# Taking the power of the node degrees in four slices instead of one piece

### What is the reference?

```python
x = x + _L0_gnn_ref(_layernorm(x, axis=-1), edge_index, ...)   # first stage prepares this: x @ W_l, x @ W_r
x = x + _L0_ffn_ref(_layernorm(x, axis=-1)[None], ...)[0]
x = x + _L1_gnn_ref(_layernorm(x, axis=-1), edge_index, W, b)  # uses dis
x = x + _L1_ffn_ref(_layernorm(x, axis=-1)[None], ...)[0]

def _L1_gnn_ref(x, edge_index, W, b):
    ...
    deg = jax.ops.segment_sum(jnp.ones(row.shape[0], dtype=x.dtype), row, num_segments=n)
    dis = jax.lax.rsqrt(deg)
    norm = dis[row] * dis[col]
    h = x @ W.T + b
    out = jax.ops.segment_sum(norm[:, None] * h[row], col, num_segments=n)
    return jax.nn.relu(out)
```

### What was edited?

The power is taken in four instructions of 20, 20, 20 and 19 columns, in POOL's turns 75, 76, 77 and 78, each behind the product of its turn. The arithmetic is the same. The last wait of POOL counts four instructions instead of one.

```diff
                 def degrees(t):
-                    if t == NT - 1:
+                    q = t - (NT - 4)
+                    if q >= 0:
+                        part = slice(20 * q, min(20 * q + 20, NT))
                         pool.wait_ge(h_deg, 2)
-                        pool.tensor_tensor(dis[:], deg1[:], mhalf[:], ALU.pow).then_inc(a_dis, 1)
+                        pool.tensor_tensor(dis[:, part], deg1[:, part], mhalf[:, part], ALU.pow).then_inc(a_dis, 1)
 
                 tiles_in_turn(NT, ((0, root), (3, att_mul), (0, degrees)))
                 pool.wait_ge(a_sc, NT)
-                pool.wait_ge(a_dis, 1)
+                pool.wait_ge(a_dis, 4)
```

### Where does the old version spend its time?

One profiled execution on the slowest core, in us unless ns is written; L12 is line 12 of the kernel. 1 busy time (PEld: TensorE's weight loads), 2 busy tenths in 40 slices (PEclk: granted clock), 3 DMA queues, 4 the chain that ended last, 5 costly groups with the idle time before them and its releaser, 6 DMA issues. The chain is left out here.

```text
span 2733.6 us, 43338 instructions
## 1 busy us (share of the span) xinstructions
PE 2118.0 (77%) x11528; PEld 1261.1 (46%) x11554; DVE 1837.2 (67%) x5188; ACT 988.2 (36%) x2224; POOL 1794.8 (66%) x2144
## 2 busy tenths in 40 slices
PE   8999999957787738999978969999998377774000
PEld 3444444435565526665644426666665244452000
DVE  4776776645555569999951116777777388886675
ACT  1111111115555515777773425555555122220000
POOL 3555555567777458887737755777777667664776
PEclk9999999978999959999999989999999599997555
DMA  5755555548999746888749976666664599996999
GB/s 198 232 190 178 191 184 182 193 147 271 307 314 312 258 154 193 256 260 262 238 180 324 409 285 211 214 220 215 212 214 138 179 342 371 366 338 242 371 383 360
DMA packets 331876, 689.90 MB, mean 252 GB/s; under 512 B 48217, under 2 KB 55347, under 8 KB 331505
## 3 DMA queue, kind: packets, MB, share of 16 engines
q1 hardware_dynamic: 220088, 404.15, 42.7%
q0 software_dynamic: 76720, 218.39, 24.5%
q10 hardware_dynamic: 34825, 64.59, 6.4%
HBM read 416.71 MB, written 287.44 MB: 258 GB/s over the span
## 5 line engine op out<-in xcount | busy, mean ns | idle before, releaser
L2122 POOL DMA_INDIRECT xg<-n_rows,ids x219 | 219.0, 1000 | 109.6 <-PE psum L154 61.6
L148 PE MATMUL psum<-wl,xT 128*128 128x512 f32 x632 | 288.8, 600 | 0.0
L148 PE MATMUL psum<-wg,yT 128*128 128x512 f32 x632 | 285.5, 595 | 0.0
L148 PE MATMUL psum<-wr,xT 128*128 128x512 f32 x632 | 284.1, 592 | 0.0
L337 ACT ACTIVATE xb<-xa,xsc 128x512 f32<-128x512 f32 x79 | 64.2, 814 | 480.3 <-POOL xsc L397 480.3
L384 POOL TENSOR_TENSOR ve<-mv,epst 128x1 f32<-128x1 f32 x79 | 51.1, 647 | 254.1 <-DVE mv L439 254.1
L1688 POOL DMA_INDIRECT slot_tokens<-sl x158 | 169.1, 1070 | 70.9 <-issue 66.9
L2295 POOL DMA_INDIRECT q<-slot_outputs,qs x158 | 167.8, 1062 | 72.3 <-issue 47.8
L154 PE MATMUL psum<-ident,xg 128*128 128x128 f32 x876 | 136.4, 294 | 92.9 <-DVE gT L2236 73.4
L148 PE MATMUL psum<-wc,x1T 128*128 128x264 f32 x632 | 162.8, 402 | 35.0 <-DVE hb L1231 27.4
L148 PEld LDWEIGHTS psum<-wr,xT 128*128 128x128 f32 x632 | 120.1, 190 | 151.2 <-issue 151.2
(11 more groups left out here) (323 smaller groups left out, 5316.5 us busy)
## 6 DMA issues: line engine op xcount, KB each, us to landing
slot_outputs<-yo ACTq DMA_DIRECT2D x54, 1024.0 KB
x_rows<-x SPq DMA_DIRECT2D x158, 256.0 KB, 3.2
edge_sums<-eo SPq DMA_DIRECT2D x29, 1056.0 KB, 6.5
edge_sums<-go SPq DMA_DIRECT2D x29, 1024.0 KB
xT<-in_xTt SPq DMA_DIRECT2D x79, 256.0 KB
xl_rows<-xl SPq DMA_DIRECT2D x79, 256.0 KB
xr_rows<-xr SPq DMA_DIRECT2D x79, 256.0 KB
residual_rows<-xb SPq DMA_DIRECT2D x79, 256.0 KB, 3.8
```

The lines of the kernel that those rows point to most:

```text
L148: last = nc.tensor.matmul(ps, lhs[:, k, :], rhs[:, k, :], start=(k == 0), stop=(k == DK - 1))
L2122: pool.indirect_dma_start(xg[:, t % 8, :], None, XN3, bass.IndirectOffsetOnAxis(ids[:, t:t + 1], 0), bounds_check=NP - 1, oob_is_err=False ...
```

### How long did it take before?

| what | number |
|---|---|
| timed runs | 2737.79, 2738.08, 2739.06 us |
| profiled execution | span 2733.6 us, 43338 instructions |
| TensorE busy over the span | 2118.0 us (77%) |
| POOL busy over the span | 1794.8 us (66%) |
| VectorE busy over the span | 1837.2 us (67%) |
| 540 to 577 us: TensorE, VectorE, POOL busy | 36.00, 20.32, 22.92 of 37.00 us |
| 577 to 588 us: TensorE, VectorE, POOL busy | 0.00, 4.55, 7.04 of 11.00 us |
| granted TensorE clock, same two stretches | 1.00 and 0.68 of full speed |
| SyncE at the end of the stage, its own stores landed | waits 6.4 us for the other engines |

### Faster or slower?

Run time stayed within half a per cent, down by 0.22%.

| | before | four slices |
|---|---|---|
| timed runs side by side, median of 20 each | 2739.22 us | 2733.29 us |
| ratio, 95% interval | | 0.9978 (0.9968 to 0.9988) |
| profiled execution: own time and span | span 2733.6 us | 2729.28 and 2727.6 us |
| POOL's first gather of the second stage begins | 588.81 us | 583.82 us |
| SyncE's wait for the other engines at the stage's end | 6.4 us | 1.3 us |

The account below looks back on a forecast made before the run. POOL's power was taken to hold the first stage's end; sliced, TensorE would: 576.03 plus 3.38, 1.34 and 0.73 gives 581.48 against 586.58, 5.1 us less, so 2733.0 us, range 2731.0 to 2735.6.

Parts of the forecast that it names:

- That POOL, and not TensorE, set the stage's end before: End of first stage: POOL's 12.99 us power, with three products behind it, makes VectorE wait 4.24 us and end at 586.58.
- The size of a slice: POOL's power cut up: 3.9 us for 20 columns; slices together cost some 2.5 us more than the one piece.
- The late roots: POOL's roots of turns 77 and 78 come about 1.4 and 1.9 us late; nobody waits for them at once.
- The end of the stage: First stage's end follows TensorE: evacuation at 576.03, then 3.38, 1.34 and 0.73 us, giving 581.48 against 586.58.
- That the gain passes the barrier: Barrier after the first stage passes on the 5.1 us; SyncE's stores, done at about 580.4, don't hold it.
- That the later stages only shift: Stages behind the barrier: they begin 5.1 us earlier.
- That TensorE's clock eats the gain: From 588 to 700 us: clock staying at 0.68 makes 75.18 us busy 87.3, total about 2745 us; slower given 0.03.
- The chances: Whole kernel's time: faster by over 0.2% 0.37, within 0.2% 0.60, slower 0.03; forecast 0.19% below before.

### Why was the prediction right?

The prediction was 2733.0 us and a gain of 5.1; measured were 2733.29 us and, side by side, 6.0 us (interval 3.3 to 8.8). That the total came within 0.3 us is luck: single runs scatter over some 15 us, and the interval of the gain is 5.5 us wide. That the gain came as forecast is not: read from the start of the second stage, it is 5.1 us. The main cause is the place of the power, which stood ahead of three products of POOL that VectorE needed at the end of the first stage. One uncut power, moved from turn 78 to turn 75, brings the second stage's start to 583.74 us, the four slices over turns 75 to 78 to 583.82, no power at all to 583.67; before it was 588.81, and with the four slices all in turn 78 it is 589.88. Counted from POOL's root of turn 75, which stands ahead of the power in all five kernels, that is 40.88, 40.89, 40.88, 45.98 and 47.25 us.

- **That POOL, and not TensorE, set the stage's end before** was right. VectorE waited 4.24 us for the product behind the power; with the change that wait is gone and the add begins at 577.63 instead of 581.68.
- **The size of a slice**, estimated at 3.9 us for 20 columns from a line through powers of 4 and of 79 columns (1.46 and 12.99 us), was a little high: 3.54 us. Four together take 14.01 us against 12.99 for the one, 1.0 us more where 2.5 were said. The row of 4 columns was the wrong price. In the kernel before, 15 of the 20 powers of that row began about 0.1 us inside a step of VectorE and took 1.46 us, as the first two lines below; the four of the same size that began with none running took 1.01 to 1.04, as the third. A line through 1.02 and 12.99 gives an estimate of 3.57 us for 20 columns.

```profile
1087.10 0.68 DVE L1224 SCALAR_TENSOR_TENSOR x<-mi,xq 128x512 f32<-128x512 f32 x1
1087.22 1.46 POOL L1107 TENSOR_TENSOR sB<-sB,mhalf 128x4 f32<-128x4 f32 x1
...
1389.01 1.03 POOL L1107 TENSOR_TENSOR sB<-sB,mhalf 128x4 f32<-128x4 f32 x1
```

- **The late roots**: the slices made the roots of turns 77 and 78 late by 0.96 and 0.71 us instead of 1.4 and 1.9 (558.07 and 564.69 against 557.01 and 563.88, less the 0.10 by which the whole trace stands later here). Neither moved the end: TensorE's last product was evacuated at 576.13 us, before the change at 576.03, which is the same 0.10.
- **The end of the stage** was worked out from the last evacuation of TensorE's product (576.03), the time to the end of the VectorE step that POOL's last product waits for (3.38), POOL's last product with its hand-over (1.34) and VectorE's last sum (0.73): 581.48 us. It came at 581.59: the evacuation began 0.10 later, the rest is exact to 0.01. That chain held because each step was read where POOL was not yet in the way: the 3.38 one turn earlier, the other two behind the power in the same trace.
- **What the sum left out** is that POOL's product behind the last slice would meet VectorE's add of tile 77: that add took 1.82 us instead of 0.69. It cost nothing, since VectorE's next wait for TensorE took it up (2.35 us where it was 3.48).
- **That the gain passes the barrier**: the second stage starts 4.99 us sooner by the trace's own clock and 5.09 counted from the root of turn 75, against 5.1 said. SyncE, whose stores were said to be done in time, still waited 1.3 us for the other engines, where it had waited 6.4. So an estimate of what any further shortening of this tail could bring before the stores set the end is 1.3 us.
- **That the later stages only shift** agrees with the total, which can't show it to a microsecond: the profiled spans differ by 6.0 us, 4.99 up to the second stage's start and 1.0 behind it (2144.8 against 2143.8 us), and that rest differed by up to 8.3 us between executions of the same instructions. The other 1.0 us isn't put down to the change.
- **That TensorE's clock eats the gain**, the way to a slower time, didn't come. It needed a granted clock of 0.68 in the 112 us from the start of the second stage; that clock was 0.79 before (588 to 700 us) and 0.81 after (583 to 695 us), a mean between the two levels of 1.2 and 2.4 GHz, with TensorE busy 75.18 and 74.43 us. In the same rows of 40 slices of the page, TensorE's granted clock reads as follows, first before and then after:

```profile
PEclk9999999978999959999999989999999599997555
```

```profile
PEclk9999999978898959999989979999999599997555
```

  Behind the first stage four digits are lower by one after the change, where a slice of the page (some 68 us) holds slightly other work, while the mean granted clock over the whole span was 0.902 before and 0.905 after: the clock took nothing that these rows show.
- **The chances**: 0.60 was given to a change within 0.2% and 0.37 to a larger gain. The measured gain of 0.22% is just past that bound, its interval of 0.12 to 0.32% lies on both sides of it, and the 5.1 us of the first stage alone are 0.19%: the totals don't tell which of the two came.

What the slices do that the earlier place alone doesn't: they spare VectorE a stall. With one uncut power in turn 75 VectorE waited 5.16 us at its add in turn 77, and its waits for TensorE, before the change 2.73 and 3.37 us at the next two evacuations, paid for it: the second of them began at 569.19 us, where it had begun at 569.17. Three evacuations were left behind the stall, and two were enough. The cut is no part of the measured gain.

### What carries over to other kernels?

At the end of a stage that goes tile by tile, look at what one engine does between its last tiles that nobody needs yet: in the last turn there is no later turn to hide it in. Here 5.1 of the power's 12.99 us came out at the barrier. Move it a few turns ahead first; cutting it up is only needed if the stall that it makes there is longer than the waits that the turns behind it still have. And where the total scatters by more than the change is worth, as here, read the change from the start of the next stage, counted from an instruction shortly ahead of the edit: that agreed to 0.01 us over the three kernels whose power doesn't hold the end, where the starts themselves agreed to 0.15.

And before a row is taken as a price, look at what ran beside it: of the powers of 4 columns most were 0.44 us dearer than those that met no step of VectorE.

### What did the runs show of the hardware?

An add of VectorE with both operands in on-chip memory (SBUF) takes 0.69 us (the median of the 79 adds of the first stage), and took 1.82 us where it began together with a product of POOL. The timelines of VectorE and of POOL in the kernel with four slices:

```profile
557.03 0.69 DVE L546 TENSOR_TENSOR mm<-xl,xr 128x512 f32<-128x512 f32 x1
...
563.90 0.69 DVE L546 TENSOR_TENSOR mm<-xl,xr 128x512 f32<-128x512 f32 x1
...
570.76 1.82 DVE L546 TENSOR_TENSOR mm<-xl,xr 128x512 f32<-128x512 f32 x1
570.77 1.26 POOL L406 TENSOR_TENSOR la<-mm,att_b 128x512 f32<-128x512 f32 x1
```

The add ended at 572.58, 0.55 us after the product's end at 572.03: it was held for about the length of the product. In three other traces an add met a product and ended the same 0.55 us behind it: before the change (1.64 us, ending at 583.32), with one uncut power in turn 75 (0.81 us, 571.50) and with all four slices in turn 78 (1.64 us, 584.39). The adds at 557.03 and 563.90 lie inside slices of the power (554.56 to 558.10 and 561.18 to 564.72) and took 0.69 us all the same. The Trainium skill's page "SBUF — State Buffer", section "Who interferes with whom", says that an instruction of VectorE with two inputs in SBUF contends with one of GpSimd that reads SBUF, and calls the contention an exclusive lock. The add beside the product agrees with that; which of the two was first can't be told from starts 0.01 us apart. The adds inside the power, which reads two SBUF tiles as well, do not, and there the measurement decides. Why the power leaves VectorE alone isn't shown by these runs.

The other way round VectorE did lengthen the power. The 15 powers of 4 columns that began inside a VectorE step with both inputs in SBUF took 1.46 us, the four that began with no step running 1.01 to 1.04. With all four slices in turn 78, the second began at 570.64 us, inside an add (570.47 to 571.16), and took 3.92 us where the two other slices of 20 columns took 3.55 and 3.53. That the step holds the power is argued from where they lie; no run moved one away from the other.

The first step of POOL's root is shorter behind other work: it took 0.66 us after a wait and 0.19 us directly behind a slice. The whole root didn't always gain by it. From its first step to the product behind it, it took 2.22 us in turn 76 (551.11 to 553.33); directly behind a slice 1.89 and 1.51 us in turns 77 and 78, but 2.48 us in turn 77 with one uncut power in turn 75, where later steps took longer.
